# The norm of the scan rows folded into W_ctx, a group's tail on one expert group, and softplus moved on ScalarE

## The chip, the cores and the metric

The kernel runs on one core of a Trainium2 chip. The metric is the device time of one execution in microseconds. TensorE does matrix products and transposes, VectorE and ScalarE elementwise work, GpSimd the products of the scan and small powers, SyncE issues the transfers.

## What is computed

Four blocks over 2048 tokens of 128 features, each with a residual and a layer norm around it: a higher-order linear attention with 16 heads, a mixture of 8 experts with 2 shared ones, a selective scan (the third block), and a gelu mixture whose two experts are chosen from the pooled tokens. The change is in the third block and in the order of the work around it. Of the reference, that block and its frame are:

```python
delta = jax.nn.softplus(x @ W_delta)
B_sel = x @ W_B
C_sel = x @ W_C
A = -jnp.exp(A_log)
ssm_out = _selective_scan(x, delta, A, B_sel, C_sel)     # h = h*exp(delta*A) + delta*x*B ; y = h.C
ssm_out = _layernorm(ssm_out, ln_gamma, ln_beta)
context = ssm_out @ W_ctx * context_scale
...
x = x + _layernorm(<context of the normed x>, axis=-1)
x = x + _layernorm(<gelu mixture of the normed x>, axis=-1)
```

## The kernel before

Tokens are worked in 16 tiles of 128 (P) and 8 groups of two tiles (GT = 2, NG = 8). Every engine has its program written out by hand, in order; engines meet only at semaphores, so a wait holds everything behind it on its engine.

**Order of the work.** An attention slot s (0 to 16) does the attention of tile s, finishes that of tile s-1 and normalises tile s-2. Behind slots 3, 5, ... 15 stands an expert group (the mixture of group 0 to 6, ten expert steps), and behind slot 16 that of group 7. In slots 4, 6, ... 16 the group whose experts have just run is *prepared* for the scan: norm, transposes, products with W_B, W_C, W_delta, softplus. The scan of a group is eight steps (NH), four per slot from slot 5 on: ScalarE writes decays into PSUM banks 6 and 7 (`decay_step`, L1302), GpSimd or VectorE makes the drive (L669, L1684), VectorE scans (L1698), GpSimd multiplies with C (`weighted`, L686) and sums. Groups 6 and 7 are scanned behind the last expert group; there TensorE sums (`state_sum`, L1195) and VectorE makes most drives. Then follow the last tail, the choice of two experts from the pooled rows, and the gelu mixture.

**The tail of a scanned group** is this chain: `y_turn` (TensorE, rows to tokens), `y_moments` (VectorE), `y_power` (GpSimd), `y_shift` (VectorE), `y_normed` (ScalarE, L1435), `yn_turn` (TensorE, back to features), `y_scaled` (ScalarE, gamma and beta, L1446), `context` (TensorE with W_ctx, L1111), `context_copy` (ScalarE, L1453), `context_moments` (VectorE), `k_power` (GpSimd), `context_sum` (VectorE, L1845), `k_power`, `ff_shift` (VectorE), `ff_normed` (ScalarE), `ff_turn` (TensorE) and `ff_copy` (ScalarE, L1462). `row_stats` is what a moments step issues: bn_stats for two tiles, bn_aggr for two, one addition. Expert group k carries the first part, up to the context product, for group k-2, and the second part for group k-3 (`beside_experts`). Groups 5 to 7 have parts behind the last expert group, in the order written there.

**In an expert step** i TensorE does twelve products (L1141 to L1143) into four banks and then the product of step i-1 with w2T (L1076); ScalarE does two silus (L1473), VectorE two hid products (L1863) and `add_result` (L1807). The next step's L1141 waits for the hid product of the one before, because it frees the bank. VectorE's routing stands at steps 0 to 3, and its part of the tails behind `add_result`.

**In an attention slot** ScalarE copies each job's bank to SBUF (`copy`, L1358); jobs share a ring of five banks, so `a2` and `a3`, the second half of the scores (L920), use the banks of `o0` and `o1`. The masks are VectorE's (L1897), and the slot ends on TensorE with the product with Wo (L1037). ScalarE's order in a preparing slot is ... kt0, kt1, behind(2), row_normed (L1320, which waits for VectorE's c_bias, L1674), softplus_terms (L1344 to L1348, on the result of L1175), o0, o1, y copy.

## Time and profile before

| | us |
|---|---|
| runs shown, median (lowest to highest) | 729.64 (724.52 to 729.82) |
| the profiled execution | 729.11 |
| its span, first to last instruction | 727.3 |
| TensorE busy | 638.8 (88%) |
| VectorE busy | 500.0 (69%) |
| ScalarE busy | 353.2 (49%) |
| GpSimd busy | 326.9 (45%) |

The mean granted clock of TensorE is 0.951 of full speed. Busy time of TensorE counts overlapping instructions once. All times below are from the span's start.

### The profile page before, as it was taken

What the parts mean: (1) busy time and instruction counts of PE and PEld (TensorE: products, weight loads), DVE (VectorE), ACT (ScalarE), POOL (GpSimd) and SP (SyncE); (2) the same over time, 40 slices, a digit from 0 to 9 for tenths busy, and PEclk for the clock granted to TensorE, in tenths of its full rate; (3) what the DMA queues carried; (4) which work ended last, traced back from release to release, by engine and by line L of the source; (5) the groups of instructions that cost most, each with busy time, mean ns of one, the idle gap of its engine ahead of it and who ended that gap; (6) DMA issues with size and microseconds to landing.
All of it is one profiled execution on the core that took longest, in us unless ns stands there. A gap on an engine that the chain in (4) does not pass through costs nothing. (4 is left out here: it accounts for less than half of the span.)

```text
span 727.3 us, 18057 instructions
## 1 busy us (share of the span) xinstructions
PE 638.8 (88%) x6992; PEld 568.9 (78%) x6992; DVE 500.0 (69%) x1360; ACT 353.2 (49%) x817; POOL 326.9 (45%) x328
## 2 busy tenths in 40 slices
PE   4999899999999998999999989999995876446994
PEld 4898799899889987998899879988994774334773
DVE  6576576277757665777577667766777789846886
ACT  2533434563746463647454655465454355422441
POOL 3044001160476056614761566157516627622763
PEclk9999999999999999999999999999999886855998
DMA  8400000341145013401350224023501604201000
GB/s 308 140 16 10 8 1 16 90 99 35 22 113 132 2 46 90 118 15 29 106 131 2 47 87 132 1 48 87 132 2 48 215 1 137 96 1 58 1 30 29
DMA packets 35129, 48.86 MB, mean 67 GB/s; under 512 B 3810, under 2 KB 16740, under 8 KB 34660
## 3 DMA queue, kind: packets, MB, share of 16 engines
q1 hardware_dynamic: 35044, 47.71, 23.8%
q8 instruction: 56, 0.92, 0.5%
q14 instruction: 29, 0.24, 0.1%
HBM read 42.20 MB, written 1.31 MB: 60 GB/s over the span
## 5 line engine op out<-in xcount | busy, mean ns | idle before, releaser
L1358 ACT ACTIVATE arena<-bank 128x512 f32<-128x512 f32 x222 | 122.6, 595 | 89.3 <-PE bank L912 39.4
L1473 ACT ACTIVATE arena<-bank 128x256 f32<-128x256 f32 x160 | 61.5, 384 | 122.5 <-PE bank L1143 122.5
L1141 PE MATMUL bank<-arena_r,weights_r 128*128 128x256 f32 x320 | 98.2, 307 | 6.6 <-DVE arena L1863 5.2
L1897 DVE TENSOR_TENSOR arena<-bank,mask 128x512 f32<-128x512 f32 x128 | 79.9, 683 | 30.9 <-PE bank L935 19.1
L1863 DVE TENSOR_TENSOR arena<-bank,arena 128x256 f32<-128x256 f32 x160 | 66.6, 423 | 45.0 <-ACT arena L1473 43.2
L1143 PE MATMUL bank<-arena_r,weights_r 128*128 128x256 f32 x320 | 91.2, 285 | 0.0
L1142 PE MATMUL bank<-arena_r,weights_r 128*128 128x256 f32 x320 | 91.2, 285 | 0.0
L1076 PE MATMUL bank<-w2T,arena 128*128 128x128 f32 x640 | 86.1, 278 | 0.2
L1076 PEld LDWEIGHTS bank<-w2T,arena 128*128 128x128 f32 x640 | 79.3, 193 | 1.2 <-DVE arena L1863 0.9
L1698 DVE TENSOR_TENSOR_SCAN hs<-bank,state,drive 128x256 f32<-128x256 f32 x96 | 66.5, 735 | 10.1 <-ACT bank L1302 7.8
L1141 PEld LDWEIGHTS bank<-arena_r,weights_r 128*128 128x128 f32 x320 | 61.6, 193 | 9.2 <-DVE arena L1863 7.5
L669 POOL TENSOR_TENSOR drive<-dx,bc_ring 128x512 f32<-128x512 f32 x48 | 61.2, 1276 | 16.2 <-DMA bc_ring<-bc_rows 15.7
L686 POOL TENSOR_TENSOR hc<-hs,bc_ring 128x512 f32<-128x512 f32 x42 | 53.9, 1283 | 31.5 <-DVE hs L1698 31.4
L1302 ACT ACTIVATE bank<-delta,negA 128x256 f32<-128x256 f32 x128 | 55.3, 470 | 22.9 <-DVE weights L1698 14.0
L1142 PEld LDWEIGHTS bank<-arena_r,weights_r 128*128 128x128 f32 x320 | 61.9, 193 | 0.0
L1143 PEld LDWEIGHTS bank<-arena_r,weights_r 128*128 128x128 f32 x320 | 61.7, 193 | 0.0
L693 POOL TENSOR_TENSOR y_sum<-y_sum,hc 128x512 f32<-128x512 f32 x42 | 53.5, 1273 | 0.9
L1907 DVE TENSOR_TENSOR arena<-bank,arena 128x512 f32<-128x512 f32 x28 | 19.3, 689 | 49.6 <-PE bank L892 49.6
L643 POOL TENSOR_TENSOR r_rstd<-r_var,neg_half 128x2 f32<-128x2 f32 (+1 forms) x12 | 10.0, 831 | 90.9 <-DVE r_var L1640 90.5
L920 PE MATMUL bank<-arena 64*128 64x128 f32 x512 | 34.7, 282 | 9.7 <-ACT arena L1358 9.7
L813 POOL TENSOR_TENSOR weights_r<-arena,weights_r 128x512 fp32r<-128x512 f32 x24 | 32.8, 1378 | 22.0 <-DVE weights_r L2096 22.0
L920 PEld LDWEIGHTS bank<-arena 64*128 64x128 f32 x512 | 30.7, 189 | 12.4 <-ACT arena L1358 10.7
(214 smaller groups left out, 1395.7 us busy)
## 6 DMA issues: line engine op xcount, KB each, us to landing
bc_ring<-bc_rows SPq DMA_DIRECT2D x48, 512.0 KB, 5.1
arena<-bc_rows SPq DMA_DIRECT2D x16, 512.0 KB, 9.8
arena<-arena SPq DMA_DIRECT2D x32, 128.0 KB, 5.2
x<-x_dram SPq DMA_DIRECT2D x4, 256.0 KB, 7.4
weights<-w1T_dram SPq DMA_DIRECT2D x1, 1024.0 KB, 5.6
weights<-w3T_dram SPq DMA_DIRECT2D x1, 1024.0 KB, 7.8
w2T<-w2T_dram SPq DMA_DIRECT2D x1, 1024.0 KB, 10.0
arena<-W_dram SPq DMA_DIRECT2D x4, 256.0 KB, 2.8
```

Source lines behind the costliest of these rows:

```text
L669: pool.tensor_tensor(pair(drive_of(j)), dx_twice(g), pair(bc_of(j)[:, 0]), ALU.mult)\
L920: ins = pe.matmul(bank[bank_of(f"a{2 * w + r}")][:, i * P:(i + 1) * P], k_T[half, cols], q_T[now][half, cols], start=True, stop=True)
L1076: ins = pe.matmul(b[:, k * P:(k + 1) * P], hid[:, i % 2, m, k * P:(k + 1) * P], w2T[:, e, m, :], start=(k == 0 and m == 0 and i != 1), sto ...
L1141: pe.matmul(ab, w_hi[:, e, part_m], xg_hi, start=True, stop=False)
L1142: pe.matmul(ab, w_hi[:, e, part_m], xg_lo, start=False, stop=False)
L1143: ins = pe.matmul(ab, w_lo[:, e, part_m], xg_hi, start=False, stop=True)
L1302: ins = act.activation(bank[DECAY[j % 2]][:, u * G:(u + 1) * G], delta_of(g), ACT.Exp, scale=negA[:, 2 * n + u:2 * n + u + 1])
L1358: act.activation(dst, bank[bank_of(job)][:], ACT.Copy).then_inc(drained[bank_of(job)], 1)
L1473: act.activation(sil[:, m, :], bank[2 * m][:, 0:G], ACT.Silu).then_inc(sil_ready, 1)
L1698: dve.tensor_tensor_scan(pair(hs_of(j))[:, u], bank[DECAY[j % 2]][:, u * G:(u + 1) * G], pair(drive_of(j))[:, u], state[:, 2 * n + u:2 * n ...
L1863: dve.tensor_tensor(hid[:, i % 2, m, :], bank[2 * m + 1][:, 0:G], sil[:, m, :], ALU.mult)\
L1897: dve.tensor_tensor(dst, bank[bank_of(job)][:], mask[:], ALU.mult)\
```

## The change

1. **The norm folded.** The scan rows y are multiplied raw: with W the centred and scaled W_ctx, the kernel forms W' = gamma * W - (1/D) * sum over features of gamma * W, and ctx_beta = beta . W. The product is y . W', and each row is scaled behind it by its rstd, plus ctx_beta (`context_rows` on VectorE). y_shift, y_normed, yn_turn, y_scaled and context_copy go. W' is made once, behind expert group 0: two broadcasts on VectorE in slot 3, two products on TensorE (`fold_products`), a copy, a scaling and a subtraction on VectorE (`fold_norm`); ScalarE waits for them before it goes on.
2. **One group's tail beside one expert group.** Expert group k carries the whole tail of group k-2: on TensorE `y_parts` (row transposes and product together) at step 1 and `ff_turn` at step 9, on VectorE y_moments, context_rows, context_sum and ff_shift at steps 4 to 7 (5 to 8 in the last group), on ScalarE ff_normed at step 8. Behind the last expert group only the tails of groups 6 and 7 are left.
3. **ScalarE in a preparing slot**: softplus_terms ahead of behind(2), and row_normed behind the copies of o0 and o1.
4. In the last tail one split of tokens moves behind ff_shift; in the scan of group 7 ff_turn of group 6 moves one step up.

```diff
+def tail_banks(g):
+    return (6, 7, 6) if g < TAIL_LATE - 1 else (6, 7, 3) if g < TAIL_LATE else (2, 4, 3)

 def beside_experts(k):
-    a, b = k - 2, k - 3
-    return (a if 0 <= a < A_LATE else None), (b if 0 <= b < B_LATE else None)
+    return k - 2 if 0 <= k - 2 < TAIL_LATE else None
...
 # GpSimd
             for j in range(EARLY, NSTEP):
                 weighted(j)
-                if j == EARLY + 2:
-                    k_power(2 * B_LATE)
-                elif j == EARLY + 4:
-                    k_power(2 * B_LATE + 1)
-                elif j == first:
+                if j == first:
                     y_power(NG - 2)
+                elif j == first + 1:
+                    k_power(2 * (NG - 2))
                 elif j == first + 3:
-                    k_power(2 * (NG - 2))
-                elif j == first + 4:
                     k_power(2 * (NG - 2) + 1)
...
 # TensorE
-            def y_turn(g):
+            def y_parts(g):
...
+                rows, product, _ = tail_banks(g)
+                turn_rows(bank[rows], lambda k: tile_T(GT * g + k), ytok_filled)
                 for k in range(GT):
-                    ins = pe.matmul(b[:, k * P:(k + 1) * P], y_n[:, k * P:(k + 1) * P], W_ctx[:], start=True, stop=True)
+                    ins = pe.matmul(bank[product][:, k * P:(k + 1) * P], tile_T(GT * g + k), W_ctx[:], start=True, stop=True)
                 ins.then_inc(ctx_filled, 1)
...
+            def fold_products():
+                pe.wait_ge(fold_rows_ready, 1)
+                for k in range(2):
+                    ins = pe.matmul(bank[DECAY[1]][:, k * P:(k + 1) * P], r_val[:, k, :], W_ctx[:], start=True, stop=True)
+                ins.then_inc(fold_filled, 1)
...
-                    if a is not None:
+                    if tail_group is not None:
                         if i == (4 if last else 1):
-                            y_turn(a)
-                        elif i == (8 if last else 6):
-                            yn_turn(a)
-                        elif i == 8:
-                            context(a)
-                    if b_part is not None and i == NE - 1 and not last:
-                        ff_turn(b_part)
+                            y_parts(tail_group)
+                        elif i == NE - 1 and not last:
+                            ff_turn(tail_group)
+                    if g == 0 and i == NE - 1:
+                        fold_products()
...
             for j in range(first, NSTEP):
-                if j == first + 1:
-                    yn_turn(NG - 2)
-                elif j == first + 2:
-                    context(NG - 2)
-                elif j == NSTEP - 1:
+                if j == NSTEP - 2:
                     ff_turn(NG - 2)
                 state_sum(j)
...
 # ScalarE, attention_slot
                 copy("kt1", k_T[:, W:2 * W])
+                if prepared is not None:
+                    softplus_terms(prepared)
                 if s not in EXPERTS_AFTER:
                     behind(2)
-                if s >= 2:
+                if s >= 2 and prepared is None:
                     row_normed(s - 2)
-                if prepared is not None:
-                    softplus_terms(prepared)
                 if not first:
                     copy("o0", o_T[:, 0:W])
                     copy("o1", o_T[:, W:2 * W])
+                if s >= 2 and prepared is not None:
+                    row_normed(s - 2)
...
 # ScalarE, expert_group
-                    if a is not None:
-                        if i == (7 if last else 5):
-                            y_normed(a)
-                        elif i == (9 if last else 7):
-                            y_scaled(a)
-                    if b_part is not None and i == (9 if last else 8):
-                        ff_normed(b_part)
+                    if tail_group is not None and i == (9 if last else 8):
+                        ff_normed(tail_group)
                 act.preload_act_table_set("natural_log_exp_and_others")
...
+                elif g == 0:
+                    act.wait_ge(ctx_folded, 1)
...
 # VectorE
+            def fold_norm():
+                dve.wait_ge(fold_filled, 1)
+                fold.wait()
+                fold.mark(dve.tensor_copy(ctx_beta[:], bank[DECAY[1]][:, 0:D]))
+                fold.mark(dve.tensor_scalar(W_ctx[:], W_ctx[:], gamma[:, 0:1], None, ALU.mult))
+                fold.wait()
+                dve.tensor_tensor(W_ctx[:], W_ctx[:], bank[DECAY[1]][:, D:2 * D], ALU.subtract).then_inc(ctx_folded, 1)
...
+            def context_rows(g):
+                b = bank[tail_banks(g)[1]]
+                dve.wait_ge(ctx_filled, g + 1)
                 dve.wait_ge(y_rstd_ready, g + 1)
+                for k in range(GT):
+                    ins = dve.scalar_tensor_tensor(out=ctx_v[:, k, :], in0=b[:, k * P:(k + 1) * P], scalar=y_rstd[:, k:k + 1],
+                                                   in1=ctx_beta[:], op0=ALU.mult, op1=ALU.add)
+                ins.then_inc(ctx_ready, 1)
+                dve.wait_ge(ctx_ready, g + 1)
+                row_stats(tail, [ctx_v[:, k, :] for k in range(GT)], k_stats, k_mv, k_var, k_var_ready)
...
-                        if i == 3 + late:
-                            y_moments(a)
-                        elif i == 4 + late:
-                            y_shift(a)
-                    if b_part is not None:
-                        if i == (6 if late else 5):
-                            context_moments(b_part)
-                        elif i == (7 if late else 6):
-                            context_sum(b_part)
-                        elif i == (8 if late else 7):
-                            ff_shift(b_part)
+                        if i == (5 if last else 4):
+                            y_moments(tail_group)
+                        elif i == (6 if last else 5):
+                            context_rows(tail_group)
+                        elif i == (7 if last else 6):
+                            context_sum(tail_group)
+                        elif i == (8 if last else 7):
+                            ff_shift(tail_group)
...
                 scan_step(late[i])
-                if i == 2:
-                    context_moments(B_LATE)
-                elif i == 4:
-                    context_sum(B_LATE)
-                elif i == 5:
-                    ff_shift(B_LATE)
...
                 if n == 0:
                     y_moments(NG - 2)
                 elif n == 1:
-                    y_shift(NG - 2)
+                    context_rows(NG - 2)
                 elif n == 3:
-                    context_moments(NG - 2)
+                    context_sum(NG - 2)
                 elif n == 4:
-                    context_sum(NG - 2)
-                elif n == 5:
                     ff_shift(NG - 2)
...
             y_moments(NG - 1)
             split_tokens(0)
-            y_shift(NG - 1)
+            context_rows(NG - 1)
             split_tokens(1)
-            split_tokens(2)
-            context_moments(NG - 1)
             context_sum(NG - 1)
             ff_shift(NG - 1)
+            split_tokens(2)
```

## Rows read from the trace of the kernel before

**Rows 1.** Waits of TensorE, 120 to 560 us: total us, times, longest.

```profile
PE bank L920 <- ACT arena L1358: 8.7, 5, 2.4
PE bank L1141 <- DVE arena L1863: 3.4, 5, 0.7
```

**Rows 2.** Timeline of TensorE, a preparing slot; start, us, what, [idle before].

```profile
268.65 0.70 PE L1175 MATMUL bank<-xT,W_delta 128*128 128x256 f32 x2
...
273.29 1.16 PE L920 MATMUL bank<-arena 64*128 64x128 f32 x16
276.84 1.60 PE L920 MATMUL bank<-arena 64*128 64x128 f32 x16 [2.38 <-ACT arena L1358]
...
300.63 2.05 PE L1037 MATMUL bank<-Wo,arena 128*128 128x128 f32 x16
```

**Rows 3.** Timeline of ScalarE, the same slot.

```profile
269.61 1.06 ACT L1358 ACTIVATE arena<-bank 128x512 f32<-128x512 f32 x2
...
274.11 0.49 ACT L1320 ACTIVATE xn<-x,c_bias,c_rstd 128x128 f32<-128x128 f32 x1 [2.54 <-DVE c_bias L1674]
...
275.68 0.58 ACT L1358 ACTIVATE arena<-bank 128x512 f32<-128x512 f32 x1
```

**Rows 4.** Timelines of VectorE and GpSimd, that slot and an earlier one.

```profile
201.98 0.16 DVE L1674 SCALAR_TENSOR_TENSOR c_bias<-c_mv,c_rstd 128x1 f32<-128x1 f32 x1 [1.52 <-POOL c_rstd L638]
...
272.86 1.21 DVE L1674 SCALAR_TENSOR_TENSOR c_bias<-c_mv,c_rstd 128x1 f32<-128x1 f32 x1 [1.53 <-POOL c_rstd L638]
...
274.60 1.27 DVE L1897 TENSOR_TENSOR arena<-bank,mask 128x512 f32<-128x512 f32 x2
...
272.79 1.27 POOL L669 TENSOR_TENSOR drive<-dx,bc_ring 128x512 f32<-128x512 f32 x1
```

**Rows 5.** Busy time by stretch: length, busy us (count) per engine, PEclk, DMA.

```profile
277.00:281.00 4.00, 4.00 (x29) 3.78 (x29) 2.59 (x5) 0.00 (x0) 0.00 (x0) 0.57 0.92 225
```

**Rows 6.** Timeline of TensorE beside the experts of group 3.

```profile
314.83 0.38 PE L1141 MATMUL bank<-arena_r,weights_r 128*128 128x256 f32 x1 [0.68 <-DVE arena L1863]
...
317.17 0.36 PE L1141 MATMUL bank<-arena_r,weights_r 128*128 128x256 f32 x1
...
319.58 0.38 PE L824 MATMUL bank<-ident,y_n 128*128 128x128 f32 x2
...
322.31 0.39 PE L1141 MATMUL bank<-arena_r,weights_r 128*128 128x256 f32 x1
```

**Rows 7.** Timeline of VectorE beside the experts of group 3.

```profile
313.46 0.49 DVE L1633 BATCH_NORM_STATS2 y_stats<-bank 128x6 f32<-128x128 f32 x2
...
314.35 0.76 DVE L1863 TENSOR_TENSOR arena<-bank,arena 128x256 f32<-128x256 f32 x2
...
320.31 0.61 DVE L1845 SCALAR_TENSOR_TENSOR x<-r_val,k_rstd,x 128x128 f32<-128x128 f32 x2
...
321.83 0.76 DVE L1863 TENSOR_TENSOR arena<-bank,arena 128x256 f32<-128x256 f32 x2
```

**Rows 8.** Timeline of ScalarE behind the experts of group 0.

```profile
119.05 1.08 ACT L1358 ACTIVATE arena<-bank 128x512 f32<-128x512 f32 x2 [3.24 <-PE bank L878]
```

**Rows 9.** Busy time by stretch, the scans behind the last experts.

```profile
597.00:643.00 46.00, 26.36 (x82) 18.68 (x82) 38.33 (x87) 22.71 (x71) 29.18 (x23) 0.74 0.29 92
```

**Rows 10.** Timeline of VectorE in the last scans.

```profile
620.72 0.49 DVE L1633 BATCH_NORM_STATS2 y_stats<-bank 128x6 f32<-128x128 f32 x2 [0.86 <-PE bank L824]
...
628.75 0.50 DVE L1633 BATCH_NORM_STATS2 k_stats<-bank 128x6 f32<-128x128 f32 x2 [1.28 <-PE bank L1111]
...
643.76 0.50 DVE L1633 BATCH_NORM_STATS2 y_stats<-bank 128x6 f32<-128x128 f32 x2 [5.42 <-PE bank L824]
```

**Rows 11.** Timelines of ScalarE and VectorE in the last tail.

```profile
642.84 0.38 ACT L1545 ACTIVATE xT<-bank 128x256 f32<-128x256 f32 x1 [1.19 <-PE bank L1195]
...
645.10 0.69 DVE L2019 TENSOR_TENSOR arena_r<-xT,arena_r 128x512 fp32r<-128x512 f32 x1
...
651.16 0.61 DVE L1845 SCALAR_TENSOR_TENSOR x<-bank,k_rstd,x 128x128 f32<-128x128 f32 x2 [0.81 <-POOL k_rstd L723]
```

More of the change, by code:

```diff
@@ L1520, in _ @@
             decay_step(EARLY + 1)
-            context_copy(A_LATE - 1)
-            ff_copy(B_LATE - 1)
+            ff_copy(TAIL_LATE - 1)
             late = list(range(EARLY, (NG - 1) * NH))
@@ L1533, in _ @@
             softplus_terms(NG - 1)
-            for j in late[4:6]:
-                behind_scan(j)
-            ff_normed(B_LATE)
-            for j in late[6:]:
+            for j in late[4:]:
                 behind_scan(j)
@@ L1549, in _ @@
                 behind_scan(j)
-                if j % NH == 1:
-                    y_normed(NG - 2)
-                elif j % NH == 2:
-                    y_scaled(NG - 2)
-                elif j % NH == 5:
+                if j % NH == 4:
                     ff_normed(NG - 2)
-            ff_copy(NG - 2)
+                elif j % NH == 6:
+                    ff_copy(NG - 2)
             y_out(NG - 1)
-            y_normed(NG - 1)
-            y_scaled(NG - 1)
             act.preload_act_table(ACT.Gelu)
@@ L1819, in y_moments @@
             def y_moments(g):
-                b = bank[a_bank(g, 0)]
+                b = bank[tail_banks(g)[0]]
                 dve.wait_ge(ytok_filled, g + 1)
                 row_stats(tail, [b[:, k * P:(k + 1) * P] for k in range(GT)], y_stats, y_mv, y_var, y_var_ready)
-            def y_shift(g):
+            def context_rows(g):
+                b = bank[tail_banks(g)[1]]
+                dve.wait_ge(ctx_filled, g + 1)
                 dve.wait_ge(y_rstd_ready, g + 1)
-                bias_of(y_bias[:], y_mv, y_rstd[:]).then_inc(y_bias_ready, 1)
-            def context_rows(g):
-                b = bank[a_bank(g, 2)]
-                return [b[:, k * P:(k + 1) * P] if g >= A_LATE else ctx_v[:, k, :] for k in range(GT)]
-            def context_moments(g):
-                if g >= A_LATE:
-                    dve.wait_ge(ctx_filled, g + 1)
-                else:
-                    dve.wait_ge(ctx_drained, g + 1)
-                row_stats(tail, context_rows(g), k_stats, k_mv, k_var, k_var_ready)
+                for k in range(GT):
[4 more added lines that the diff above has]
+                row_stats(tail, [ctx_v[:, k, :] for k in range(GT)], k_stats, k_mv, k_var, k_var_ready)
             def context_sum(g):
                 rows = [x[:, GT * g + k, :] for k in range(GT)]
-                context = context_rows(g)
                 dve.wait_ge(k_rstd_ready, 2 * g + 1)
                 for k in range(GT):
-                    ins = dve.scalar_tensor_tensor(out=rows[k], in0=context[k], scalar=k_rstd[:, k:k + 1],
+                    ins = dve.scalar_tensor_tensor(out=rows[k], in0=ctx_v[:, k, :], scalar=k_rstd[:, k:k + 1],
                                                    in1=rows[k], op0=ALU.mult, op1=ALU.add)
@@ L1855, in expert_group @@
             def expert_group(g):
-                a, b_part = beside_experts(g)
-                late = 2 if g == NG - 1 else 0
+                tail_group = beside_experts(g)
+                last = g == NG - 1
                 for i in range(NE):
@@ L1962, in _ @@
                     if EXPERTS_AFTER[s] == 0:
+                        fold_norm()
                         dve.wait_ge(expA_ready, 1)
```

118 lines of the change are left out of this document (35 added, 83 removed).

## The prediction

> **What bounds the kernel now.** I read the waits of TensorE over the middle of the span first. From 120 to 560 us, thirteen attention slots and six expert groups, TensorE waits for little else than two things: the score product at L920, five times and 8.7 us in all, for a ScalarE copy, and the first expert product L1141, five times and 3.4 us, for VectorE [rows 1]. Between such waits its instructions stand end to end, so this stretch is set by TensorE's own work plus its waits, and a microsecond taken from either is a microsecond of the span. The stretch behind the last expert group is different: VectorE is busy 38.3 of 46.0 us there and TensorE 26.4 [rows 9]. The last tail is a chain of single short instructions on four engines [rows 11]. So the change has to be priced by three rules, one per stretch.
>
> **The wait at L920.** In a slot that prepares a group, ScalarE copies kt0 and kt1, then normalises a row (L1320), then does the three softplus instructions, and only then copies o0 and o1. TensorE's second half of the scores reuses the banks of o0 and o1. In the slot at 270 us the kt copies end at 270.67, but the row's norm starts at 274.11, because ScalarE waited 2.54 us for c_bias; with softplus behind it the o copies start only at 275.68, and TensorE waits 2.38 us [rows 2, 3]. The change puts softplus in front and the row's norm behind the o copies. Softplus needs the product L1175, which ends by 269.35 [rows 2], so it can run from 270.7 to about 272 (about 1.2 us, since the row's norm ends at 274.6 and the o copies start at 275.7). The o products are done by 273.29, where the first score half follows them on TensorE [rows 2]; two copies at 0.53 us each end by about 273.3 to 274.3, and the second half is due at 273.29 + 1.1 = 274.4. The wait goes to nothing. All five waits have this form, so the term is **-8.7**, with 0 as its other end and half of it where something else is late next. Late next would be VectorE, which still waits for the same c_rstd: its c_bias ends at 274.07 and its masks start at 274.60 [rows 4]. Four of them at 0.64 us end at 277.2. TensorE's second half would end at 275.5 and the product L1037, 2.05 us [rows 2], at 277.5; only then does the next slot ask for the first two masks, done at 275.9, and later for the other two. That holds with 0.3 to 1.6 us to spare. What is queued behind the moved row norm is only the y copy, which waits for the product L1037 anyway.
>
> Why was c_bias late? It takes 1.21 us in that slot, beginning 0.07 us after a GpSimd multiply, and 0.16 us in an earlier preparing slot [rows 4]. The operands are the same, so I read the 1.05 us as a wait for GpSimd. By the Trainium skill, page "SBUF — State Buffer", section "SBUF: two separate sides", a VectorE instruction with two SBUF inputs and a GpSimd instruction that reads SBUF exclude each other for a whole instruction. The trace agrees. The rule speaks against one part of the change: context_sum of the last two groups took one input from PSUM and now takes both from SBUF, so by the rule each may wait for one GpSimd product. By it the sum would be up to 1 us less good for the one of them that stands beside GpSimd's products.
>
> The longest of the five waits is followed by a stretch in which the granted clock is 0.57, that is mostly 1.2 instead of 2.4 GHz [rows 5]; 4 us at 0.57 cost about 1.7 us of TensorE work. An equal wait in a later slot has no such stretch behind it. With the wait gone I count **-1.6**; ends 0 and -1.7.
>
> **Beside the experts (groups 2 to 6).** Before, one expert group carried y_moments at step 3, y_shift at 4 and the scaled product's path for group k-2, and the context's moments, sum and shift at steps 5 to 7 for group k-3. Now all belong to k-2, at steps 4 to 7. TensorE loses two transposes at step 6, which take 0.38 us in the record and overlap their neighbours [rows 6]: I take half, **-0.2** each group. The product and its row transposes only move to step 1. Group 2 gets an ff_turn which it had not, but the last expert product waits for hid there anyway, so it costs 0 to 0.2.
>
> VectorE's side work decides the waits. y_moments runs 313.46 to 314.35, and TensorE goes on at 314.83, 0.48 behind it; context_sum runs 320.31 to 321.83 and TensorE goes on at 322.31, again 0.48 behind [rows 6, 7]. A step began at 314.83, the next at 317.17, so one takes 2.34. The next two would start at 317.17 + 2.34 + 0.2 = 319.7 and at 322.06, so the second wait is 0.25. Without it context_sum, begun at 320.31, could have lasted until 321.58, 1.27 us, or 1.05 without the transposes: so much side work a step leaves room for. After the change: step 3 has only the routing, so the wait of 0.68 shrinks to about 0.04; y_moments (0.89) at step 4 fits. context_rows is two scaled sums and a row_stats, the same five shapes as context_sum, so 1.52: a wait of 0.48. Then context_sum, 1.52, starts already late: 0.39. Sum 0.9 after against 0.68 + 0.25 before: no gain, no loss. GpSimd's powers stay hidden: two hid products and an add_result stand between each variance and the work that uses its power. Without that cover each would cost the 0.81 us that it costs in the last tail [rows 11]. **Five groups: -1.1**; ends +3 (context_rows or the powers cost 0.8 more each group) and -3.
>
> ScalarE loses y_normed, y_scaled and context_copy in each group. It waits for TensorE in nearly every step, so this is worth nothing here.
>
> **The fold (once).** Two broadcasts at slot 3, two products behind expert group 0, as the transposes at 0.2 us each on TensorE, half of it inside its wait for hid (**+0.2**), and three small VectorE instructions, 1 us at the rate of a row_stats in rows 7. Behind them ScalarE waits for the folded weights, then for negA, then copies w0. It waits 3.24 us at that place for TensorE now [rows 8]; the fold and the wait back take about 1.3 of that. Without this cover they would cost 1.3.
>
> **Expert group 7.** -0.2 for the transposes, +0.5 and +0.1 for the two late side works, and -0.5 at its end, where y_scaled no longer stands between the last silu and the table load on ScalarE: **-0.1**.
>
> **The scans behind it (597 to 643).** VectorE is the bound, so its own work counts. Removed: the late group's context_moments, 0.9 (a row_stats, as y_moments in rows 7), and its context_sum, 1.5 (rows 7). Of the later group, the wait for the transposed rows, 0.86, disappears because they come earlier, and the wait of 1.28 for the context product, because this product no longer needs y_normed, a second transpose and y_scaled [rows 10]. Added: context_rows 1.52 in place of context_moments 0.92, +0.6. Sum -3.9. At its end VectorE waits 5.42 us for the last products and their turn [rows 10]; ff_turn now stands before the last two sums instead of between them, and there is less of a backlog: 0 to -1.5, I take -0.9. **-4.8**; ends -7 and -2, which leaves room for a wait of 1.05 in context_sum like c_bias's [rows 4].
>
> **The last tail (643 to 651).** From y_out to context_sum the chain takes 642.84 to 651.16, 8.3 us, through y_normed, a transpose, y_scaled and the product [rows 11]. Afterwards: row transposes and product start together; y_moments' end at +1.9 as before, one split of tokens (645.10 is its second half) to +2.9, context_rows +1.6 = 4.5, another split +1.1 = 5.6. The power fits beside the split. The third split now stands behind ff_shift, where VectorE waits anyway for ScalarE's norm, a transpose and the last copy. **-2.7**; ends -1.5 and -3.5.
>
> **The sum.** -8.7 - 1.6 - 1.1 + 0.2 - 0.1 - 4.8 - 2.7 = -18.8. Against the profiled execution (729.1 us, span 727.3) that is 710.3. The median of the runs shown is 0.5 above it, so I say **710**, 2.7% faster. The likeliest case's own range is 704 to 716.
>
> **The rivals.**
> *VectorE takes over the wait in the prepared slots.* Speaks for it: c_bias stays at 274.07. Against: the room worked out above. Half of 8.7 stays, and with it the clock's fall: 710 + 4.4 + 1.6 = 716. Chance 0.10.
> *The side work in the expert groups costs more.* All tail work on one group in consecutive steps; if context_rows also waits for its power, 0.81 us in six groups: 715. Against: the other work between. Chance 0.08.
> *The late scans are bound elsewhere.* VectorE would reach the last group's first drive 2 to 3 us earlier, and if the spread rows land later than that, or ScalarE's decays set the pace, the 4.8 are lost: 715. For it: nothing in the trace shows these rows waited for. Chance 0.10.
> *Slower: TensorE's clock.* Each of the two new waits per expert group could be followed by a stretch at 1.2 GHz like [rows 5]. Twelve of them at 1.7 us are 20 us, and stretches twice as long 40: 730 to 750. It decides from 1.6 us a wait on. Against: five waits of 0.68 us draw none now. Chance 0.02.
> *No effect.* The waits at L920 have another cause, and so do the late ones: 726 to 729. Chance 0.02.
> The forecast's own chance is 0.68.
>
> Two of the middle cases together reach 720, and the low end takes the far ends of the late terms: **704 to 719**. About 1% is what a measurement can tell from no change: faster than 722.3 has 0.96, within 1% 0.025 (no effect, and the mild end of the clock's case), slower 0.015.
>
> **What would show each step.** The waits of L920 for ScalarE gone from the middle; if they are there, the first term is wrong. In an expert group, a wait of L1141 at step 5 gone and two of 0.4 to 0.5 at steps 7 and 8. From one expert group's start to the next, (8.7 + 1.6 + 1.1) / 5 = 2.3 us less on average. The time from the last expert group's end to y_out 4.8 less. context_sum 5.6 us behind y_out instead of 8.3. The prediction is wrong if the groups' period does not fall, or if the clock falls in the middle.

## The result, and the profile after

The changed kernel takes 709.13 us, the median of 4 runs (707.29 to 713.01), against 727.76 of before in the same comparison: a ratio of 0.973 (95% interval 0.969 to 0.978), 2.7% faster. 710 was predicted. In two later comparisons it took 710.71 (ratio 0.974, 0.970 to 0.978) and 710.55 us (0.976, 0.972 to 0.979). The profiled execution took 707.29 us (span 705.5), 21.8 less than that of before; it is the fastest seen, and the profiles of the later two took 712.21 and 712.41. So the sum is checked below against three profiles.

**The wait at L920 is gone.** These are the waits of TensorE, 120 to 560 us, the view of [rows 1] (L920 of before is L905 now, L1141 is L1115, L1863 is L1795). The largest:

```profile
PE bank L809 <- ACT xn L1284: 2.8, 1, 2.8
PE bank L1022 <- ACT arena L1322: 1.4, 1, 1.4
PE bank L920 <- ACT arena L1322: 1.4, 1, 1.4
PE bank L1115 <- DVE arena_r L1672: 1.3, 1, 1.3
PE bank L1115 <- DVE arena L1795: 1.1, 5, 0.2
```

No score product waits in a preparing slot; the four at the head stand once each, in slot 16 or behind it. The slot of [rows 2] to [rows 4] now, timeline of TensorE:

```profile
265.52 0.70 PE L1146 MATMUL bank<-xT,W_delta 128*128 128x256 f32 x2
...
270.16 2.06 PE L905 MATMUL bank<-arena 64*128 64x128 f32 x32
272.14 2.05 PE L1022 MATMUL bank<-Wo,arena 128*128 128x128 f32 x16
```

ScalarE and VectorE in that slot (L1308 to L1312 are softplus, L1322 the copies, L1284 the row's norm, L1602 c_bias, L1826 the masks):

```profile
267.42 0.36 ACT L1308 ACTIVATE soft<-bank 128x256 f32<-128x256 f32 x1
...
269.20 1.08 ACT L1322 ACTIVATE arena<-bank 128x512 f32<-128x512 f32 x2 [0.43 <-PE bank L863]
...
270.99 0.49 ACT L1284 ACTIVATE xn<-x,c_bias,c_rstd 128x128 f32<-128x128 f32 x1 [0.70 <-DVE c_bias L1602]
```

```profile
269.70 1.25 DVE L1602 SCALAR_TENSOR_TENSOR c_bias<-c_mv,c_rstd 128x1 f32<-128x1 f32 x1 [1.53 <-POOL c_rstd L628]
...
271.48 2.47 DVE L1826 TENSOR_TENSOR arena<-bank,mask 128x512 f32<-128x512 f32 x4
```

All 32 score products are one block. c_bias is as late as before (1.25 us, [rows 4] has 1.21) and the row's norm still waits for it, but in this slot only the y copy stands behind that norm now.

**The groups.** From the start of the first expert group to that of the last is 90.40 to 549.44, 459.0 us; before it was 91.63 to 564.60, 473.0. The granted clock over this stretch is 1.00 (0.99 before). Expert group 3, TensorE (compare [rows 6]) and VectorE (compare [rows 7]):

```profile
309.34 0.37 PE L1115 MATMUL bank<-arena_r,weights_r 128*128 128x256 f32 x1
312.14 0.38 PE L1115 MATMUL bank<-arena_r,weights_r 128*128 128x256 f32 x1 [0.23 <-DVE arena L1795]
314.85 0.39 PE L1115 MATMUL bank<-arena_r,weights_r 128*128 128x256 f32 x1
317.20 0.37 PE L1115 MATMUL bank<-arena_r,weights_r 128*128 128x256 f32 x1
```

```profile
307.78 0.48 DVE L1561 BATCH_NORM_STATS2 y_stats<-bank 128x6 f32<-128x128 f32 x2
...
310.15 0.60 DVE L1767 SCALAR_TENSOR_TENSOR r_val<-bank,y_rstd,ctx_beta 128x128 f32<-128x128 f32 x2
...
312.85 0.60 DVE L1777 SCALAR_TENSOR_TENSOR x<-r_val,k_rstd,x 128x128 f32<-128x128 f32 x2
```

A free step takes 2.34 us (314.85 to 317.20 is 2.35). The step behind context_rows takes 2.80 and the one behind context_sum 2.71: 0.46 and 0.37 too long, 0.83 together, where 0.87 was worked out. The second of the two shows no idle time at all; it is seen only from start to start.

**The last scans did less than predicted.** The chain of waits there, what ended last (start, us, what), and VectorE at the same place:

```profile
592.10 0.36 SPq L564
...
592.57 8.51 DMA arena<-bc_rows
```

```profile
581.19 1.39 DVE L1626 TENSOR_TENSOR_SCAN weights<-bank,state,arena 128x256 f32<-128x256 f32 x2
...
597.55 1.65 DVE L1612 TENSOR_TENSOR weights<-dx,arena 128x512 f32<-128x512 f32 x1
601.16 0.69 DVE L1612 TENSOR_TENSOR weights<-dx,arena 128x512 f32<-128x512 f32 x1 [1.97 <-DMA arena<-bc_rows]
...
611.66 1.60 DVE L1777 SCALAR_TENSOR_TENSOR x<-r_val,k_rstd,x 128x128 f32<-128x128 f32 x2
...
618.65 2.67 DVE L1626 TENSOR_TENSOR_SCAN weights<-bank,state,weights 128x256 f32<-128x256 f32 x4
...
624.80 0.50 DVE L1561 BATCH_NORM_STATS2 y_stats<-bank 128x6 f32<-128x128 f32 x2 [3.48 <-PE bank L809]
```

The first of the eight transfers is issued at 592.10 and lands 5.2 us later, in time for its drive at 597.55. The second is issued at 592.57, lands 8.5 us later, at 601.08, and VectorE waits 1.97 us for it. That wait did not exist before. The second transfer of before, with its landing, and the first two drives of its group 7 (issues, landing, VectorE):

```profile
608.20 0.41 SPq L574 DMA_DIRECT2D arena<-bc_rows  x1
DMA to landing us min/median/max: 8.3/8.3/8.3
617.26 1.29 DVE L1684 TENSOR_TENSOR weights<-dx,arena 128x512 f32<-128x512 f32 x2
```

It landed at 616.5, and its drive, the second of the two, started at 617.87: the slack was 1.4 us. Two of VectorE's instructions with both inputs in SBUF take 1.65 and 1.60 us now where their kind takes 0.66 and 0.58. GpSimd's products with C hold TensorE's sums about as long as before: these are the waits from 590 to 645 us before, and from 575 to 630 us now.

```profile
PE bank L1195 <- POOL weights L686: 8.0, 5, 2.7
PE bank L1166 <- POOL weights L676: 9.2, 4, 3.4
```

**The last tail** answers to [rows 11]:

```profile
626.77 0.61 DVE L1767 SCALAR_TENSOR_TENSOR r_val<-bank,y_rstd,ctx_beta 128x128 f32<-128x128 f32 x2
...
629.36 0.61 DVE L1777 SCALAR_TENSOR_TENSOR x<-r_val,k_rstd,x 128x128 f32<-128x128 f32 x2
```

y_out starts at 623.89, so context_sum is 5.5 us behind it (predicted 5.6, before 8.3).

### The profile page after: what moved, and what is told of

The parts are those of the page before. It is cut to its first block, busy times and chain, and to the rows that moved or that the text cites. A ratio compares the mean times of both kernels' runs of the same rounds, so it can differ in the third digit from the quotient of the medians.

```text
span 705.5 us, 18004 instructions
## 1 busy us (share of the span) xinstructions
PE 632.1 (90%) x6980; PEld 563.4 (80%) x6980; DVE 504.8 (72%) x1373; ACT 342.0 (48%) x787; POOL 325.8 (46%) x328
## 3 DMA queue, kind: packets, MB, share of 16 engines
HBM read 42.20 MB, written 1.31 MB: 62 GB/s over the span
## 4 chain that ended last, share of the span: by engine, by line
PE 76%; DVE 13%; issue 4%; DMA 2%; POOL 2%; ACT 2%; SPq 0%; POOLq 0%; DVEq 0%; ACTq 0%
PE bank L1061 9%; PE bank L1115 5%; PE bank L1117 5%; PE bank L1116 5%; PE bank L886 4%; PE bank L877 4%; PE bank L905 4%; PE bank L990 4%; PE bank L1022 4%; PE bank L920 4%; PE bank L863 4%; PE bank L849 4%; PE bank L928 4%; PE bank L895 3%; PE bank L896 2%
## 5 line engine op out<-in xcount | busy, mean ns | idle before, releaser
L1322 ACT ACTIVATE arena<-bank 128x512 f32<-128x512 f32 x222 | 122.7, 596 | 87.2 <-PE bank L897 38.1
L1115 PE MATMUL bank<-arena_r,weights_r 128*128 128x256 f32 x320 | 98.3, 307 | 4.7 <-DVE arena L1795 2.7
L1826 DVE TENSOR_TENSOR arena<-bank,mask 128x512 f32<-128x512 f32 x128 | 79.4, 682 | 20.9 <-PE bank L920 18.3
L1795 DVE TENSOR_TENSOR arena<-bank,arena 128x256 f32<-128x256 f32 x160 | 65.9, 422 | 38.1 <-ACT arena L1421 36.3
L1115 PEld LDWEIGHTS bank<-arena_r,weights_r 128*128 128x128 f32 x320 | 61.5, 192 | 7.7 <-DVE arena L1795 5.9
L798 POOL TENSOR_TENSOR weights_r<-arena,weights_r 128x512 fp32r<-128x512 f32 x24 | 32.8, 1376 | 22.0 <-DVE weights_r L2020 22.0
L920 PE MATMUL bank<-arena 64*128 64x128 f32 x512 | 34.1, 283 | 6.2 <-DVE arena L1836 4.9
L1508 ACT ACTIVATE arena<-bank,b1s 128x512 f32<-128x512 f32 x32 | 22.1, 690 | 34.0 <-PE bank L1229 34.0
```

Source lines behind the costliest of these rows:

```text
L920: ins = pe.matmul(bank[bank_of(f"b{2 * r + u}")][:, m * P:(m + 1) * P], w_T[half, n * P:(n + 1) * P], query, start=True, stop=True)
L1115: pe.matmul(ab, w_hi[:, e, part_m], xg_hi, start=True, stop=False)
L1322: act.activation(dst, bank[bank_of(job)][:], ACT.Copy).then_inc(drained[bank_of(job)], 1)
L1795: dve.tensor_tensor(hid[:, i % 2, m, :], bank[2 * m + 1][:, 0:G], sil[:, m, :], ALU.mult)\
L1826: dve.tensor_tensor(dst, bank[bank_of(job)][:], mask[:], ALU.mult)\
```

## The experiments

Starts and ends below are read from each kernel's timelines.

### ScalarE's order alone

```diff
 (the kernel before)
                 copy("kt1", k_T[:, W:2 * W])
+                if prepared is not None:
+                    softplus_terms(prepared)
...
-                if s >= 2:
+                if s >= 2 and prepared is None:
                     row_normed(s - 2)
-                if prepared is not None:
-                    softplus_terms(prepared)
...
+                if s >= 2 and prepared is not None:
+                    row_normed(s - 2)
```

> The kernel before with one edit: ScalarE's order in a preparing slot (softplus first, the row's norm behind the o copies). My theory: the five waits of the score product are worth 8.7 us and the stretch of low clock behind one of them 1.6, so the span falls by 10 to 11 us, and this one edit carries over half of what the whole change gave. The waits of TensorE from 120 to 560 us show no score product. Rival: VectorE takes the wait over, because its c_bias stays late: 4 to 6 us, and TensorE then waits for a mask in the next slot.

Measured: 716.98 us (715.85 to 719.65) against 729.76, ratio 0.982 (0.978 to 0.986). The first lines of its TensorE waits, 120 to 560 us:

```profile
PE bank L1141 <- DVE arena L1865: 3.4, 5, 0.7
PE bank L824 <- ACT xn L1320: 2.8, 1, 2.8
```

The waits at L920 are gone, nothing takes their place, and first to last group start fell from 473.0 to 462.1: 10.9 us, 10.3 predicted for the wait and the clock. About four fifths of what the change brings in the middle (12.9 to 13.9) is this one reordering. From group 3 on a period, start to start, is 69.6 us here. Before, two of these periods had a shown wait of 1.31 us and took 71.2, so that wait cost 1.58; the one with 2.38 shown took 72.25, so it cost 2.65. These waits cost 0.27 us more than is shown of them. The period with 2.38 us and the low clock behind it fell by 4.24, which leaves 1.6 for the clock, since both kernels share everything but the order.

### Everything but ScalarE's order

The changed kernel with the block above in its old order.

> The changed kernel with ScalarE's old order in the preparing slots. My theory: the two halves of the change add up, so it is 9 to 11 us slower than the changed kernel (716 to 718 us of span) and the score product waits five times again, 8 to 9 us. Rival: the halves overlap, and it is only 5 us slower. What it also shows: whether the waits of 2.4 us bring a stretch at the lower clock again, and behind which of them.

Measured: 724.06 us (716.68 to 724.56), ratio 0.989 (0.983 to 0.996). Its TensorE waits, and the granted clock behind the first four of its five waits at the score product (by stretch: length, busy per engine, PEclk, DMA):

```profile
PE bank L905 <- ACT arena L1322: 8.7, 5, 2.4
```

```profile
204.00:210.00 6.00, 5.26 (x72) 4.88 (x76) 3.65 (x7) 2.28 (x7) 3.51 (x5) 1.00 0.59 166
276.00:281.00 5.00, 4.54 (x32) 4.45 (x32) 2.90 (x5) 0.37 (x1) 1.26 (x3) 0.66 0.72 206
348.00:354.00 6.00, 5.23 (x72) 4.84 (x76) 3.67 (x7) 2.28 (x7) 3.48 (x5) 1.00 0.70 178
420.00:425.00 5.00, 4.43 (x31) 4.24 (x32) 2.69 (x5) 0.47 (x1) 0.67 (x3) 0.66 0.52 163
```

The waits are back to the tenth. Behind the three of 1.3 us the clock stays at 2.4 GHz (1.00 from 492 to 497 us, behind the fifth, as well); both of 2.4 us are followed by a stretch at 0.66, and their periods take 73.35 and 73.32 us. In the profile of before only the first of the two did (73.54 and 72.25). Against the changed kernel's 69.1 that is 4.2 us each, 2.65 for the wait and 1.6 for the clock. So the term for the clock has its size, but whether a wait of this length draws it differs between executions; that one of the four runs took 716.68 fits this, though no profile of that run exists. What makes two of the five waits longer is c_bias: in both kernels it takes 1.21 to 1.23 us in the two slots with a wait of 2.4 us and 0.16 in the three with 1.3 ([rows 4] has one of each), so the 1.05 us that the prediction read as a wait for GpSimd come back as about 1.07 us of TensorE's. That is read from the traces; no run removes it. The middle takes 472.0 us, 12 to 13 more than in the changed kernel, where 9 to 11 was expected for the whole: two waits, not one, drew the clock. So the two halves of the change add up. The two later periods with a wait of 1.3 are 0.4 and 0.5 us shorter than before: this is what the tail on one group brings.

### VectorE's side work cut finer

Here the question was whether the two waits beside the experts come from the length of VectorE's work. `rows_first` is two scaled rows and bn_stats, `sum_first` two sums and bn_stats, `stats_rest` the aggregate and the addition; they replace context_rows at step 5, context_sum at 6 and ff_shift at 7:

```diff
+                        elif i == 5:
+                            rows_first(tail_group)
+                        elif i == 6:
+                            stats_rest()
+                        elif i == 7:
+                            sum_first(tail_group)
+                        elif i == 8:
+                            stats_rest()
+                        elif i == 9:
+                            ff_shift(tail_group)
```

> The changed kernel with VectorE's side work in expert groups 2 to 6 cut finer: two scaled rows and bn_stats at step 5, aggregate and addition at step 6, sum and bn_stats at step 7, aggregate and addition at step 8, ff_shift at step 9; ff_normed on ScalarE at step 9 and ff_turn behind the last expert product. Theory (an expert step has room for 1.05 us of side work): no step carries more than 1.05, both waits of the first expert product (0.46 + 0.37 start to start) go, five groups give 4.2 us, and the later ff_turn costs 0.2 to 0.5 a group again: a period of 68.5 instead of 69.1 and 706 to 707.5 us. Rival (the waits come from something else, such as banks or powers that are late): the waits stay or move, period 69.1 or more, 709 to 711.

Measured: 710.26 us (709.17 to 712.33), with the changed kernel at 710.71 beside it: no gain, where 706 to 707.5 was expected. But the waits moved. Its TensorE waits hold this in place of L1115:

```profile
PE bank L809 <- ACT r_val L1399: 2.4, 5, 0.5
```

Each step from the third on takes 2.33 to 2.36 us, so the theory of the room in a step holds, and the waits turned into one of 0.48 us for ff_normed, because ff_shift stood behind add_result of the last step. Together with two transposes that now stand behind the last product it ate the whole 0.8 us. The next run takes only that away:

```diff
                         dve.tensor_tensor(hid[:, i % 2, m, :], bank[2 * m + 1][:, 0:G], sil[:, m, :], ALU.mult)\
                            .then_inc(hid_ready, 1)
+                        if i == 9 and m == 0 and tail_group is not None and not last:
+                            ff_shift(tail_group)
```

> The finer cut of VectorE's side work once more, with ff_shift of step 9 between its two hid products instead of behind add_result. In the first cut both waits beside the experts went (a step took 2.34 us throughout), but ff_turn waited 0.48 us for ff_normed, five times. Theory (that wait was the price): x_ff comes 0.9 us earlier, the wait goes, period 68.6 to 68.8 instead of 69.15, 2 us over five groups. Rival (the group's end is set by the last hid product and silu whatever the cut): the period stays at 69.1.

Measured: 706.14 us (703.08 to 709.64), ratio 0.970 (0.966 to 0.974), against 0.976 (0.972 to 0.979) of the changed kernel in the same comparison. TensorE in expert group 3:

```profile
311.49 0.37 PE L1115 MATMUL bank<-arena_r,weights_r 128*128 128x256 f32 x1
313.82 0.37 PE L1115 MATMUL bank<-arena_r,weights_r 128*128 128x256 f32 x1
316.16 0.37 PE L1115 MATMUL bank<-arena_r,weights_r 128*128 128x256 f32 x1
...
319.77 0.38 PE L809 MATMUL bank<-ident,r_val 128*128 128x128 f32 x2
```

No wait is left beside the experts, and a period takes 68.5 us instead of 69.1: 3.1 to 3.4 us over five groups, by which profile of the changed kernel it is compared with, more than the 2 expected. The two intervals overlap between 0.972 and 0.974; the periods are what shows the gain.

### The last scans: which of the new costs counts

Two costs are tested here, context_sum's 1.60 us and the wait for the rows. The first repair keeps the context rows in their PSUM bank, so that context_sum has one input there:

```diff
-                    ins = dve.scalar_tensor_tensor(out=ctx_v[:, k, :], in0=b[:, k * P:(k + 1) * P], scalar=y_rstd[:, k:k + 1],
+                    ins = dve.scalar_tensor_tensor(out=b[:, k * P:(k + 1) * P], in0=b[:, k * P:(k + 1) * P], scalar=y_rstd[:, k:k + 1],
...
-                    ins = dve.scalar_tensor_tensor(out=rows[k], in0=ctx_v[:, k, :], scalar=k_rstd[:, k:k + 1],
+                    ins = dve.scalar_tensor_tensor(out=rows[k], in0=b[:, k * P:(k + 1) * P], scalar=k_rstd[:, k:k + 1],
```

> The changed kernel, but context_rows writes its rows back into the PSUM bank of the product, and row_stats and context_sum read them there, so context_sum has one SBUF input instead of two. If the 1.60 us of the first of them in the last scans is a wait for GpSimd's product (two SBUF inputs against GpSimd), it falls to about 0.6 and the span by up to 1.0 us. Rival: it is VectorE waiting for its power; then it stays at 1.6 and nothing moves. In the expert groups, where GpSimd is idle at that place, nothing changes in either case.

The second leaves out two of the eight transfers of group 7, so that two of its steps work with rows of group 6 and give other values than the reference:

```diff
+SHARED = (56, 57)
...
-                spread(j)
+                if j not in SHARED:
+                    spread(j)
```

> The changed kernel, but steps 56 and 57 of the scan take the spread rows of steps 48 and 49, so two transfers are left out and the other six start earlier. This changes the data of two steps of group 7. If the late rows are what ate VectorE's gain in the last scans (it waited 1.97 us for them, with 1.65 us in a drive before), VectorE's wait for a transfer is gone and y_out of group 7 comes 2 to 3 us earlier. Rival: the next thing (TensorE's sums at half clock, GpSimd's products) sets y_out anyway: less than 1 us.

And both together:

> The changed kernel with both repairs of the last scans: context_sum takes one input from PSUM, and the steps 56 and 57 use the rows of 48 and 49, so that two transfers are left out (the data of these two steps are changed). Theory: VectorE's stretch from the first drive of group 7 to the last scan, 23.8 us in the changed kernel, has 2 us of transfer wait and 1 us of a wait for GpSimd in it and comes to 20.7; y_out comes 3 us earlier only if TensorE's last sums run at 2.4 GHz, else 1.8. Rival (another engine sets this stretch as soon as VectorE is quicker): the stretch stays above 22.

Measured: 708.77 us (707.95 to 710.38), ratio 0.972 (0.967 to 0.976), for the first; a single run of each of the others, 708.70 and 705.46 us. The ratio of the first is the same as the changed kernel's, so its gain is read from the trace alone. context_sum beside GpSimd's products in the first:

```profile
613.33 0.58 DVE L1778 SCALAR_TENSOR_TENSOR x<-bank,k_rstd,x 128x128 f32<-128x128 f32 x2
```

1.60 became 0.58. So the rule of the Trainium skill that the prediction weighed ("SBUF — State Buffer", section "SBUF: two separate sides": a VectorE instruction with two SBUF inputs and a GpSimd instruction that reads SBUF exclude each other for a whole instruction) cost its 1 us here. The columns of this table are worked out from timelines; the changed kernel was profiled three times:

| kernel | first late scan to last scan's end | wait of y_moments behind it | last group's start to y_out |
|---|---|---|---|
| before | 40.9 | 5.42 | 78.2 |
| changed | 40.1, 40.4, 40.6 | 3.48, 5.46, 5.46 | 74.5, 77.6, 77.9 |
| context rows in PSUM | 38.8 | 4.75 | 75.5 |
| rows shared | 38.2 | 4.62 | 74.1 |
| both | 37.4 | 3.71 | 73.0 |

The prediction's own sum for the first column is 40.9 - 0.9 - 1.5 - 0.86 - 1.28 + 0.6 = 37.0, and it is nearly reached (37.4) when both costs are away. In the changed kernel 3.1 to 3.6 us of it are missing; the wait for the rows is 2.0 to 2.2 us and context_sum's price 1.0. The drive of 1.65 us is a third cost, about 1 us (the three come to somewhat more than is missing; where the rest came back is open), and no repair touches it: every kernel with the folded norm has one drive of 1.57 to 1.65 us, the first of group 7 or the one before it. That it too waits for GpSimd is read from its place beside a GpSimd product and not tested. For that reason the stretch is taken from the first late scan: from the first drive of group 7 it would hold this cost in some profiles and not in others. What each repair frees is only partly seen at y_out, because the wait behind the last scan, which is GpSimd's last product, eight sums and their turn, varies by up to 2 us.

### The changed kernel again

> The changed kernel once more, as the partner of the kernels beside it. Both theories: the profile repeats in the middle, with a group's period of 69.1 us and two waits of 0.46 and 0.37 us in each of five expert groups. For the last scans: if TensorE's clock during the last eight sums is what differs between executions, the wait of y_moments behind the last scan is 3.5 us where the sums run at 2.4 GHz and about 4.7 where they run at 1.2, with the rest of the stretch the same to 0.3 us.

> The changed kernel a third time, as the partner of the kernels beside it: about 709 to 711 us, five waits of the first expert product per pair as before, 2.0 us of VectorE's wait for the rows of group 7, and a wait of y_moments behind the last scan of 3.5 to 5.5 us, longer the lower TensorE's clock in the last sums.

Measured: 710.71 us (710.32 to 712.21) and 710.55 (709.16 to 712.99). The middle repeats: first to last group start 459.8 and 460.1, the same five waits of 1.1 us. VectorE waits 2.16 and 2.04 us for the rows. The wait of y_moments is 5.46 us in both, against 3.48 in the first profile and 4.7 expected at the low clock. The stretch of the last sums, in the third profile and the first:

```profile
624.00:629.20 5.20, 5.16 (x14) 3.53 (x12) 0.65 (x2) 0.57 (x3) 1.99 (x2) 0.50 0.01 2
```

```profile
620.00:624.40 4.40, 3.92 (x16) 2.86 (x16) 1.32 (x3) 1.26 (x6) 2.54 (x2) 0.83 0.02 4
```

The same eight sums run at 1.2 GHz throughout in one (3.62 us for the eight) and mostly at 2.4 in the other (1.98). Before they ran at 0.52 too, with 5.42. Expert group 7 differs as well: from its start to the first late scan it takes 32.6 and 32.8 us, against 31.75 in the first profile. So last start to y_out is 77.6, 77.9 and 74.5 us in three executions of the same kernel, and the first profile flatters this part.

### The rows of group 7: why so late

Eight transfers of 512 KB are issued one behind another. Here SyncE issues the first two and waits until the first has landed before it issues the other six:

```diff
             for j in range((NG - 1) * NH, NSTEP):
+                if j == (NG - 1) * NH + 2:
+                    wait_bc(sp, (NG - 1) * NH)
                 spread(j)
```

> The changed kernel, but SyncE issues the rows of steps 56 and 57 first and waits until those of 56 have landed before it issues the other six transfers of 512 KB. Theory (the eight transfers share the queues, so the first lands late because of the seven behind it): the first lands 4 to 6 us after its issue instead of 8.5, VectorE's wait of 2.0 us goes, the stretch from the first drive of group 7 to the last scan is 21.7 instead of 23.8, and y_out comes up to 2 us earlier, less where the sums then run at 1.2 GHz. Rival (a transfer out of DRAM just written starts slowly by itself): the first lands 7 to 8.5 us after its issue again and the later ones come late too: a second wait, and the stretch stays at 23.8 or grows.

Measured: 707.67 us (705.38 to 709.23), ratio 0.971 (0.967 to 0.975), 2.9 us below the changed kernel beside it; the intervals overlap. The chain of waits, the landing of the second transfer (issued at 595.73) and VectorE's first drives:

```profile
595.26 4.71 DMA arena<-bc_rows
...
600.97 9.78 DMA arena<-bc_rows
```

```profile
DMA to landing us min/median/max: 6.0/6.0/6.0
```

```profile
602.08 1.29 DVE L1614 TENSOR_TENSOR weights<-dx,arena 128x512 f32<-128x512 f32 x2
```

The 8.5 us from which the expectation starts belong to the second transfer, not to the first. The first lands 4.7 us after its issue here, and 4.9 to 5.2 in the changed kernel: it was never late. The second lands after 6.0 us, against 8.5 to 9.0 in the three profiles with the others right behind it. The wait is gone, and from the first late scan to the last scan's end it takes 38.5 us instead of 40.1 to 40.6. Last start to y_out is 74.0, with the last sums at the full clock, so the first profile's 74.5 is its partner. Of the later transfers one still takes 9.8 us, but nobody waits for it. So the lateness of the second transfer is a matter of those issued behind it; the rival, a slow start of each by itself, falls.

### A version that beats both

The finer cut with the early ff_shift, context_sum of the last two groups from PSUM, and the rows first:

> The changed kernel with the finer cut and early ff_shift, context_sum of the last two groups with one input from PSUM, and the rows of steps 56 and 57 issued first. Theory (the three are independent): -2 in the middle, -2 and -1 in the last scans, of which the clock in the last sums may take 1 to 2 back: 704 to 707 us, 0.4 to 0.8% below the changed kernel. Rival (the last scans are set by GpSimd's products and TensorE's sums): only the middle's 2 us, 707 to 709.

Measured: 704.44 us (703.18 to 705.05), ratio 0.967 (0.964 to 0.970): 6.1 us below the changed kernel in the same comparison and 3.2% below the kernel before; period 68.5, last start to y_out 73.6. The five groups give 3.0 to 3.2 us as they did alone. The two repairs of the last scans do not add in full: the stretch from the first late scan takes 38.2 us, with the rows first alone 38.5 and with the context rows in PSUM alone 38.8. Behind the first two, the rows made one wait of 0.64 us for a third, so issuing them in pairs may give a little more; that was not tried.

### The third split of tokens back

```diff
             split_tokens(1)
+            split_tokens(2)
             context_sum(NG - 1)
             ff_shift(NG - 1)
-            split_tokens(2)
```

> The changed kernel with the third split of tokens back ahead of context_sum in the last tail. Theory: the split is 1.1 us of VectorE work on the chain, and no wait covers it, so context_sum starts 6.6 us behind y_out instead of 5.5, and the end is 1.1 later. Rival (the wait of context_sum for its power covers most of it, as the 0.81 us of the kernel before): 5.8 us behind y_out and 0.3 later.

Measured: a single run, 711.23 us. y_out starts at 626.90 and context_sum at 633.44, 6.5 us behind it instead of 5.5, and from y_out to the end of the span it takes 79.8 us instead of 78.7 to 78.9. One VectorE split is 1.1 us of this chain, and the theory holds; the order in the last tail was worth that microsecond.

## Why the prediction came out as it did

The total was right to 1 us, and part of that is luck: in three profiles the start and the middle gave 2 to 4 us more than forecast, and the last group with the last scans 1 to 5 us less.

**The wait at L920, -8.7: right in its mechanism, low in size.** It went to nothing, VectorE did not take it over, and the masks begin only 0.5 us behind c_bias as worked out. The order alone brings 10.9 us, 1.6 of it the clock, so the five waits cost 9.3 instead of 8.7. The last four cost 0.27 more each than is shown (the ends of matmuls are modelled). The first, shown as 1.3, gave only 0.8; but the period that holds it takes 67.77, 67.78 and 68.76 us in three profiles of the changed kernel, so it cannot be priced closer than 1 us. The clock's -1.6 was right in size, and is drawn only sometimes.

**Beside the experts, -1.1: measured -2.2 to -2.4** for groups 2 to 6, against the order alone. The new waits came out at 0.83 us against 0.87, at the predicted steps, but the old ones had been read as 0.68 + 0.25 where start to start the first is 0.92 (314.83 against the 313.91 that a free step allows): the same 0.24. Groups 0 and 1 carry no tail. Their two periods take 136.5 us with the order alone and 135.6, 136.6 and 136.9 in three profiles of the changed kernel, so the 0.9 us of the first profile is no effect of the change. The rival that side work costs more fell: GpSimd's powers stayed hidden.

**The fold, +0.2: hidden.** It delays ScalarE's exponential to 116.30 us, and ScalarE then still waits 1.48 us for TensorE.

**Expert group 7, -0.1: too small to be told.** Start to the first late scan took 32.8 us before and 31.75, 32.6 and 32.8 in three profiles of the changed kernel. This term was not tested by a run.

**The last scans, -4.8: the step that failed.** Measured from the first late scan, y_out came 2.7 us earlier in the first profile and 0.4 and 0.3 in the other two. From the last group's start it is 3.8, 0.7 and 0.3, against 4.9 predicted for both terms. The removed work and waits were counted rightly (37.0 us worked out for the scans, 37.4 measured with two of the new costs away; the changed kernel takes 40.1 to 40.6). Wrong was the sentence that nothing shows these rows waited for: it was true of before, where the second drive came 10 us behind the first transfer's issue and its rows had landed 1.4 us earlier. VectorE came 3 us earlier behind that issue, as forecast, and the rows did not. The mechanism of the rival that the late scans are bound elsewhere, given 0.10, is what happened, and the wait took 2 us; the total stayed at 710 because the other terms made up for it. The port's 1 us was known as a bound and left out of the value, and a second instruction of that kind paid it too. The -0.9 for a smaller backlog is absent where the sums run at 1.2 GHz, which was mostly their clock before as well: 5.46 us against 5.42.

**The last tail, -2.7: right.** 5.5 us instead of 8.3, and the run with the split back confirms one of its terms at 1.1.

**The slower case** (a clock that falls behind the two new waits of each group) did not occur: 1.00 over the middle.

Sum against the third profile (712.41): start-up -0.4, middle -12.9, last group to y_out -0.3, rest -3.1, together -16.7; with the first profile -1.2, -13.9, -3.8, -2.9, together -21.8. The prediction had -11.2, -4.9 and -2.7.

## What to carry to other kernels

When an engine with an order of its own holds a bank that another waits for, look at which of its instructions waits for a third engine, and put that one last; here this gave four fifths of the gain in the middle. When a forecast makes an engine earlier, ask of each transfer it reads when it was issued and how long it takes, even if no wait shows now: the slack of before (1.4 us here) is all that can be gained without a wait. Cost a wait start to start, between two like instructions, and not by the idle time shown before the one that waited. Profile the same kernel more than once before a term of 1 us is called measured.

## What was not expected of the hardware

- Idle time shown before a matmul is 0.23 to 0.27 us less than the time lost, in five places: 0.23 and 0.46, 0.68 and 0.92, 1.31 and 1.58 twice, 2.38 and 2.65.
- The second of eight 512 KB transfers, issued back to back, lands 8.5 to 9.0 us after its issue, and 6.0 when the other six are held back; the first takes 4.9 to 5.2 us and 4.7. In the changed kernel the rate climbed slowly, DMA's last column from 592 to 604 us in steps of 2:

```profile
592.00:594.00 2.00, 2.00 (x6) 1.61 (x5) 2.00 (x4) 1.97 (x7) 0.89 (x1) 0.50 0.23 76
594.00:596.00 2.00, 2.00 (x10) 1.74 (x9) 2.00 (x4) 0.58 (x3) 2.00 (x3) 0.95 0.66 129
...
602.00:604.00 2.00, 0.00 (x0) 0.00 (x0) 1.93 (x7) 0.73 (x2) 0.77 (x1) 1.00 1.05 396
```

- Waits of the same 2.4 us on TensorE were followed by a clock of 0.57 to 0.66 in some places and executions and by 1.00 in others, and over the same last sums it was 0.50 in one execution and 1.00 in another (3.62 us and 1.98 for eight sums): up to 2 us at y_out that no edit causes.
